# A four-layer conditioned residual kernel: the layers' warm-up matmuls left out, with other orders of the steps on all five engines

## What was changed

`FILL` becomes empty: its 138 warm-up matmuls (60 in layer 1, 56 in layer 2, 22 in layer 3) are gone, and those written by hand in `once` and `cond` stay. All five lists of `ORDER` are others. Two explicit waits are added to v and coh1 on TensorE, since these steps can now come ahead of or without the q or k that used to wait for the same events. No arithmetic of a step is changed. The list of the tensor engine is shown whole, those of vector and scalar are cut.

```diff
--- before.py
+++ after.py
@@ -44,53 +44,50 @@
 
 ORDER = {
     "tensor": """
-        1.0:ortho 1.0:rank 1.0:cond 1.0:turn 1.1:mix 1.1:cond 1.0:xT 1.1:xT 1.0:q 1.0:k 1.0:v 1.1:q 1.1:v 1.1:k 1.0:smax:0-15
-        1.1:smax:0-1 1.0:probs:0-7 1.1:smax:2-5 1.0:probs:8-9 1.0:pv:0-1 1.0:probs:10-15 1.1:smax:6-9 1.0:pv:2-3 1.1:smax:10-15
-        1.1:probs:0-1 1.0:wo 1.1:probs:2-9 1.0:yT 1.1:pv:0-1 1.1:probs:10-13 1.0:ffn:0-1 1.1:probs:14-15 1.0:ffn:2-7 1.1:pv:2-3
-        1.0:down:0-5 1.1:wo 1.0:down:6-7 2.0:xT 1.1:yT 2.0:q 2.0:v 2.0:coh1 2.0:k 2.0:coh2 1.1:ffn:0 2.0:sumv 1.1:ffn:1 1.1:down:0
-        1.1:ffn:2-3 2.0:smax:0-3 1.1:down:1-3 2.0:smax:4-9 1.1:ffn:4-5 2.0:smax:10-11 1.1:ffn:6-7 1.1:down:4 2.0:probs:0-3 1.1:down:5
-        2.0:probs:4-7 2.0:smax:12-13 1.1:down:6-7 2.0:pv:0 2.1:xT 2.0:pv:1 2.0:smax:14-15 2.1:q 2.1:v 2.1:coh1 2.1:k 2.0:probs:8-9
-        2.1:coh2 2.1:sumv 2.0:probs:10-15 2.1:smax:0-3 2.0:pv:2-3 2.1:smax:4-13 2.0:wo 2.1:smax:14-15 2.1:probs:0-7 3.0:xT 3.0:mod
-        2.1:probs:8-9 2.1:pv:0-1 2.1:probs:10-15 3.0:q 3.0:k 2.1:pv:2-3 3.0:v 2.1:wo 3.0:smax:0-3 3.1:mod 3.0:smax:4-7 3.1:xT
-        3.0:smax:8-9 3.1:q 3.1:k 3.1:v 3.0:smax:10-15 3.0:probs:0-7 3.1:smax:0-7 3.0:pv:0-1 3.0:probs:8-11 3.1:smax:8-9 3.0:probs:12-15
-        3.1:smax:10-13 3.1:probs:0-1 3.1:smax:14-15 3.0:pv:2-3 3.1:probs:2-7 3.0:wo 3.1:probs:8-9 3.1:pv:0-1 3.1:probs:10-15 3.1:pv:2-3
-        3.1:wo""",
+        1.0:ortho 1.0:rank 1.0:cond 1.0:turn 1.1:mix 1.0:xT 1.1:cond 1.0:q 1.0:k 1.1:xT 1.0:v 1.1:q 1.1:k 1.0:smax:0-13 1.1:v
+        1.0:smax:14-15 1.0:probs:0-3 1.1:smax:0-1 1.0:probs:4-5 1.1:smax:2-3 1.0:probs:6-7 1.1:smax:4-9 1.0:probs:8-9 1.0:pv:0-1
+        1.0:probs:10-11 1.1:smax:10-11 1.0:probs:12-13 1.1:smax:12-13 1.0:probs:14-15 1.1:smax:14-15 1.0:pv:2-3 1.1:probs:0-7 1.0:wo
+        1.1:pv:0-1 1.1:probs:8-11 1.0:yT 1.1:probs:12-15 1.1:pv:2 1.0:ffn:0-1 1.1:pv:3 1.0:ffn:2-3 1.0:down:0 1.0:ffn:4 1.1:wo
+        1.0:ffn:5 1.0:down:1 1.0:ffn:6-7 1.0:down:2-7 2.0:xT 1.1:yT 2.0:q 2.0:k 1.1:ffn:0-5 1.1:down:0-1 2.0:smax:0-3 1.1:down:2-3
+        2.0:smax:4-9 1.1:ffn:6-7 1.1:down:4-5 2.0:smax:10-11 1.1:down:6 2.0:smax:12-13 1.1:down:7 2.0:probs:0-3 2.0:smax:14-15
+        2.1:xT 2.0:v 2.1:q 2.0:probs:4-5 2.1:k 2.0:probs:6-7 2.0:coh1 2.0:probs:8-11 2.0:pv:0 2.0:probs:12-13 2.0:pv:1
+        2.0:probs:14-15 2.0:coh2 2.1:smax:0-3 2.0:pv:2-3 2.0:sumv 2.1:smax:4-7 2.1:coh1 2.1:v 2.1:smax:8-9 2.0:wo 2.1:smax:10-15
+        2.1:coh2 3.0:xT 2.1:probs:0-7 3.0:q 3.0:k 2.1:probs:8-11 2.1:pv:0 2.1:probs:12-13 2.1:pv:1 2.1:probs:14-15 2.1:pv:2 2.1:sumv
+        2.1:pv:3 3.0:smax:0-3 3.0:v 3.0:smax:4-5 2.1:wo 3.0:smax:6-11 3.1:xT 3.0:mod 3.1:q 3.1:k 3.0:probs:0-3 3.0:smax:12-15
+        3.0:probs:4-7 3.1:v 3.1:smax:0-3 3.0:pv:0-1 3.0:probs:8-9 3.1:smax:4-7 3.0:probs:10-13 3.1:smax:8-11 3.0:probs:14-15
+        3.1:smax:12-13 3.1:mod 3.1:smax:14-15 3.1:probs:0-1 3.0:pv:2 3.1:probs:2-3 3.0:pv:3 3.1:probs:4-11 3.1:pv:0 3.1:probs:12-15
+        3.1:pv:1-3 3.0:wo 3.1:wo""",
     "vector": """
-        1.0:top 1.0:ortho 1.0:shares 1.0:cond 1.0:xn 1.1:cond 1.1:xn 1.0:xT 1.1:xT 1.0:q 1.0:k 1.1:q 1.1:k 1.0:smax:0-8 1.0:neg:0
-        1.0:smax:9-15 1.1:smax:0 1.0:neg:1 1.1:smax:1-5 1.0:pv:1 1.0:rz:0 1.0:norm:0 1.1:smax:6-8 1.1:neg:0 1.1:smax:9 1.0:pv:3
-        1.1:smax:10 1.0:rz:1 1.1:smax:11 1.0:norm:1 1.1:smax:12 1.0:oT 1.1:smax:13-15 1.1:neg:1 1.0:wo 1.0:yn 1.0:yT 1.1:pv:1 1.1:rz:0
-        1.1:norm:0 1.0:ffn:0-3 1.1:pv:3 1.1:rz:1 1.0:ffn:4-5 1.1:norm:1 1.0:ffn:6 1.1:oT 1.0:ffn:7 1.1:wo 1.0:down:7 1.1:yn 2.0:xT
-        1.1:yT 2.0:q 2.0:k 2.0:coh3 1.1:ffn:0-2 2.0:smax:0 1.1:ffn:3 2.0:smax:1-8 2.0:neg:0 2.0:smax:9-11 1.1:ffn:4-7 2.0:smax:12-13
-        1.1:down:7 2.1:xT 2.0:pv:1 2.0:smax:14-15 2.0:rz:0 2.0:neg:1 2.0:norm:0 2.1:q 2.1:k 2.1:coh3 2.1:smax:0-3 2.0:pv:3 2.1:smax:4
...
+        1.0:top 1.0:ortho 1.0:shares 1.0:cond 1.0:xn 1.1:cond 1.0:xT 1.1:xn 1.0:q 1.0:k 1.1:xT 1.1:q 1.1:k 1.0:smax:0-8 1.0:neg:0
+        1.0:smax:9-15 1.0:neg:1 1.1:smax:0-9 1.1:neg:0 1.0:pv:1 1.1:smax:10-15 1.0:rz:0 1.0:norm:0 1.0:pv:3 1.0:rz:1 1.0:norm:1
+        1.0:oT 1.1:neg:1 1.0:wo 1.1:pv:1 1.0:yn 1.0:yT 1.0:ffn:0 1.1:pv:3 1.1:rz:0-1 1.0:ffn:1-2 1.1:norm:0-1 1.1:oT 1.0:ffn:3-4
+        1.1:wo 1.0:ffn:5-7 1.1:yn 1.0:down:7 2.0:xT 1.1:yT 2.0:q 2.0:k 1.1:ffn:0-5 2.0:smax:0-8 2.0:neg:0 2.0:smax:9 1.1:ffn:6-7
+        2.0:smax:10-13 1.1:down:7 2.0:smax:14-15 2.1:xT 2.0:neg:1 2.1:q 2.1:k 2.0:pv:1 2.1:smax:0 2.0:coh3 2.1:smax:1-3 2.0:pv:3
+        2.0:rz:0-1 2.0:norm:0-1 2.1:smax:4-6 2.0:oT 2.1:smax:7-8 2.1:neg:0 2.1:smax:9-15 3.0:xT 2.1:neg:1 2.1:coh3 3.0:q 3.0:k
...
     "scalar": """
-        1.0:top 1.0:rank 1.0:turn 1.0:squares 1.1:mix 1.1:squares 1.0:xT 1.1:xT 1.0:q 1.0:k 1.0:v 1.1:q 2.0:split 1.1:k 1.1:v
-        1.0:probs:0-15 1.1:probs:0-2 1.0:wo 1.1:probs:3-9 1.0:yT 1.1:probs:10-13 1.0:ffn:0-1 1.1:probs:14-15 1.0:ffn:2-7 1.1:wo 2.0:xT
-        1.1:yT 2.0:q 2.0:v 2.0:coh1 2.0:k 2.0:coh2 1.1:ffn:0 2.0:sumv 1.1:ffn:1-7 2.0:probs:0-7 2.1:xT 2.1:q 2.1:v 3.0:split 2.1:coh1
...
+        1.0:top 1.0:rank 1.0:squares 1.0:turn 1.1:mix 1.0:xT 1.1:squares 1.0:q 1.0:k 1.1:xT 1.1:q 1.1:k 1.0:v 1.1:v 2.0:split
+        1.0:probs:0-15 1.1:probs:0-7 1.0:wo 1.1:probs:8-11 1.0:yT 1.1:probs:12-14 1.0:ffn:0 1.1:probs:15 1.0:ffn:1-6 1.1:wo
+        1.0:ffn:7 2.0:xT 1.1:yT 2.0:q 2.0:k 1.1:ffn:0-7 2.0:probs:0-3 2.1:xT 2.1:q 2.0:v 2.0:probs:4 2.1:k 2.0:probs:5-7 2.0:coh1
...
     "gpsimd": """
-        1.0:squares 1.1:squares 2.0:split 1.0:yn 1.1:yn 2.0:v 2.0:vsum 2.0:field 2.1:v 2.1:vsum 3.0:split 2.1:field 2.0:norm:1 2.0:wo
-        3.0:mod 2.1:norm:1 2.1:wo 3.1:mod 3.0:cap:0-2 3.0:cap:8-10 3.1:cap:0-2 3.0:squares 3.1:cap:8-10 3.0:resid 3.1:squares""",
+        1.0:squares 1.1:squares 1.0:yn 1.1:yn 2.0:split 2.0:v 2.0:vsum 2.0:field 2.0:norm:1 2.0:wo 3.0:split 2.1:v 2.1:vsum
+        2.1:field 2.1:norm:1 2.1:wo 3.0:cap:0-2 3.0:cap:8-10 3.1:cap:0-2 3.0:mod 3.1:mod 3.1:cap:8-10 3.0:squares 3.1:squares
+        3.0:resid""",
     "sync": """
-        1.0:stack:0-1 1.1:stack:0-1 1.0:max:0-1 1.1:max:0-1 3.0:load 2.0:stack:0-1 2.0:max:0-1 2.1:stack:0-1 2.1:max:0-1 3.0:stack:0-1
-        3.0:max:0 3.1:stack:0-1 3.0:max:1 3.1:max:0-1 3.0:resid 3.1:resid""",
+        1.0:stack:0-1 1.1:stack:0-1 1.0:max:0-1 1.1:max:0-1 2.0:stack:0-1 2.0:max:0-1 2.1:stack:0-1 3.0:load 2.1:max:0-1
+        3.0:stack:0-1 3.0:max:0 3.1:stack:0-1 3.0:max:1 3.1:max:0-1 3.0:resid 3.1:resid""",
 }
 
 
 
 FILL = {
-    (1, 'probs', 0, 1): 4, (1, 'probs', 4, 0): 3, (1, 'probs', 8, 1): 4, (1, 'pv', 1, 1): 12, (1, 'pv', 2, 0): 1, (1, 'pv', 3, 0):
-    6, (1, 'q', 0, 0): 1, (1, 'smax', 0, 0): 6, (1, 'smax', 0, 1): 2, (1, 'smax', 4, 0): 8, (1, 'smax', 6, 0): 1, (1, 'smax', 8, 0):
-    2, (1, 'smax', 10, 0): 2, (1, 'smax', 12, 0): 2, (1, 'smax', 14, 0): 3, (1, 'wo', 0, 0): 1, (1, 'xT', 0, 1): 2, (2, 'probs', 8,
-    0): 8, (2, 'probs', 8, 1): 4, (2, 'pv', 1, 0): 6, (2, 'pv', 1, 1): 4, (2, 'pv', 3, 1): 14, (2, 'q', 0, 0): 1, (2, 'smax', 0, 1):
-    3, (2, 'smax', 10, 1): 2, (2, 'smax', 12, 1): 2, (2, 'wo', 0, 1): 8, (2, 'xT', 0, 0): 4, (3, 'probs', 0, 0): 1, (3, 'probs', 2,
-    0): 2, (3, 'pv', 1, 1): 2, (3, 'pv', 2, 1): 7, (3, 'q', 0, 1): 2, (3, 'smax', 6, 0): 1, (3, 'smax', 8, 1): 1, (3, 'wo', 0, 1): 6}
+}
 
 ONCE = ("turn", "ortho", "top", "shares")
 FI = 0.3 * 0.7
@@ -1339,9 +1336,14 @@
                     if what == "v":
 
                         bank = head.wait_free(pe, n, b, "v")
+                        pe.wait_ge(*L.xt.at(b, 2))
+                        if n > 1:
+                            pe.wait_ge(s_lo, later_split[n, "w_in"])
                         in_parts(of, x_lo[n].at(b, 1), lambda part, *rest: tokens_first(bank, w_in[part][:, 2], *rest)).then_inc(head.sem, 1)
                     if what == "coh1":
                         bank = head.wait_free(pe, n, b, "coh1")
+                        pe.wait_ge(*L.xt.at(b, 2))
+                        pe.wait_ge(s_lo, later_split[n, "w_in"])
                         in_parts(of, x_lo[n].at(b, 1), lambda part, *rest: outputs_first(bank, w_in[part][:, 3], *rest)).then_inc(head.sem, 1)
                     if what == "coh2":
```

More of the change, by code:

```diff
@@ L55 @@
-        3.0:smax:8-9 3.1:q 3.1:k 3.1:v 3.0:smax:10-15 3.0:probs:0-7 3.1:smax:0-7 3.0:pv:0-1 3.0:probs:8-11 3.1:smax:8-9 3.0:probs:12-15
-        3.1:smax:10-13 3.1:probs:0-1 3.1:smax:14-15 3.0:pv:2-3 3.1:probs:2-7 3.0:wo 3.1:probs:8-9 3.1:pv:0-1 3.1:probs:10-15 3.1:pv:2-3
-        3.1:wo""",
-    "vector": """
-        1.0:top 1.0:ortho 1.0:shares 1.0:cond 1.0:xn 1.1:cond 1.1:xn 1.0:xT 1.1:xT 1.0:q 1.0:k 1.1:q 1.1:k 1.0:smax:0-8 1.0:neg:0
-        1.0:smax:9-15 1.1:smax:0 1.0:neg:1 1.1:smax:1-5 1.0:pv:1 1.0:rz:0 1.0:norm:0 1.1:smax:6-8 1.1:neg:0 1.1:smax:9 1.0:pv:3
-        1.1:smax:10 1.0:rz:1 1.1:smax:11 1.0:norm:1 1.1:smax:12 1.0:oT 1.1:smax:13-15 1.1:neg:1 1.0:wo 1.0:yn 1.0:yT 1.1:pv:1 1.1:rz:0
-        1.1:norm:0 1.0:ffn:0-3 1.1:pv:3 1.1:rz:1 1.0:ffn:4-5 1.1:norm:1 1.0:ffn:6 1.1:oT 1.0:ffn:7 1.1:wo 1.0:down:7 1.1:yn 2.0:xT
```

(25 more changed lines are left out.)

## What the kernel has to compute

```python
def L0(x, spectral_coeff, rank_coeff, input_basis, mode_to_rank, output_basis):
    mtr = _orthogonalize_mode_to_rank(mode_to_rank)      # Cholesky of a 64 x 64 gram
    proj = einsum('bsd,kd->bsk', x, input_basis) * spectral_coeff[:, None, :]
    hidden = einsum('bsk,kr->bsr', proj, mtr) * rank_coeff[:, None, :]
    return einsum('bsr,ro->bso', hidden, output_basis)

def L1(x, t, ...):
    x = x + attention(tc_rmsnorm(x, t, g1, b1), Wq, Wk, Wv, Wo)     # 16 heads of 16
    return x + swiglu(tc_rmsnorm(x, t, g2, b2), gate_w, hid_w, out_w)   # hidden 1024

def L2(x, c, ...):
    q, k, v = x @ Wqkv.T + bqkv
    attn = softmax(q k^T / 4)
    coh = sigmoid(tanh(concat(x, c) @ Wc1.T + bc1) @ Wc2.T + bc2)   # per token and head
    mod = attn * coh[..., None]
    mod = mod / (mod.sum(-1) + 1e-8)
    fa = softmax(fp @ pe.T)                 # fp: layernorm of a small MLP of c
    mod = (1 - fi) * mod + fi * fa
    return (mod @ v) @ Wout.T + bout

def L3(x, mask, c, ...):
    scores = where(mask, -inf, q k^T / 4)
    out = (softmax(scores) @ v) @ Wo.T
    xn = out / rms(out) * rms_scale
    shift, sc = split(silu(c) @ Wc.T + bc)
    return xn * (1 + sc) + shift

def reference(x, cond_256, cond_64, mask, ...):      # x: 16 x 256 x 256
    x = x + L0(x, cond_256, cond_64, ...)
    x = x + L1(x, cond_256, ...)
    x = x + L2(x, cond_256, ...)
    x = x + L3(x, mask, cond_256, ...)
    return x
```

## Where the time went without the edit

| | |
|---|---|
| median of 2 runs | 302.25 us (301.14 to 303.36) |
| profiled execution, its own time | 299.3 us |
| span of the slowest core in it (core 2) | 297.2 us (the cores: 289.2 to 297.2 us) |
| granted TensorE clock, core 2 | 0.917 (the cores: 0.894 to 0.933) |
| PE busy | 230.7 us, 78% |
| PEld busy | 155.1 us, 52% |
| DVE busy | 187.7 us, 63% |
| ACT busy | 118.2 us, 40% |
| POOL busy | 62.5 us, 21% |
| share of the chain that ended last | PE 51%, DVE 25%, ACT 7%, issue 6%, POOL 5%, DMA 4% |

### Its profile

How to read it: one execution, slowest core, us unless ns; L and a number is a source line. 1 busy time by engine, 2 the same in 40 slices (tenths; PEclk the granted TensorE clock), 3 DMA queues, 4 the chain that set the end, 5 groups by cost and what they waited for, 6 DMA issues and landing times.

```text
span 297.2 us, 4905 instructions; the slowest of 8 cores (289.2 to 297.2 us)
## 1 busy us (share of the span) xinstructions
PE 230.7 (78%) x1607; PEld 155.1 (52%) x1607; DVE 187.7 (63%) x885; ACT 118.2 (40%) x257; POOL 62.5 (21%) x87
## 2 busy tenths in 40 slices
PE   0008969737898588779998999998789988789971
PEld 0007344314693244539886988684365656444530
DVE  2999189965327945926175369462973579998322
ACT  1002772303632244286115411529039222775721
POOL 8600100021106000020002500037111130444521
PEclk9999977957599957979999999999869999997998
DMA  3799950000083000030001500014000503100011
GB/s 74 146 146 272 310 184 1 2 1 1 1 302 124 1 1 2 2 109 0 2 0 35 214 0 4 0 61 154 2 1 4 213 0 145 72 2 3 0 37 35
DMA packets 10751, 19.82 MB, mean 67 GB/s; under 512 B 2208, under 2 KB 4324, under 8 KB 10214
## 3 DMA queue, kind: packets, MB, share of 16 engines
q1 hardware_dynamic: 10726, 19.51, 21.4%
HBM read 9.45 MB, written 0.52 MB: 34 GB/s over the span
## 4 chain that ended last, share of the span: by engine, by line
PE 51%; DVE 25%; ACT 7%; issue 6%; POOL 5%; DMA 4%; SPq 0%; ACTq 0%; POOLq 0%; DVEq 0%
PE bank L1443 8%; DVE rowmax L672 7%; PE bank L1400 6%; PE bank L1265 6%; PE bank L1238 4%; PE bank L1457 4%; PE bank L1423 4%; PE bank L1383 4%; PE bank L1365 4%; DMA cvec<-in_cond_64t 3%; ACT work L1122 3%; PE bank L1272 2%; DVE raw L530 2%; DVE raw L538 2%; DVE raw L536 2%
## 5 line engine op out<-in xcount | busy, mean ns | idle before, releaser
L1122 ACT ACTIVATE work<-bank 128x512 f32<-128x512 f32 x84 | 43.6, 607 | 28.3 <-PE bank L1383 28.1
L672 DVE TENSOR_REDUCE rowmax<-bank 128x2 f32<-128x512 f32 x64 | 39.8, 673 | 10.9 <-PE bank L1365 10.8
L1238 PE MATMUL bank<-big_k,ident_bf 128*128 128x512 bf16 x103 | 31.6, 422 | 12.5 <-DVE rowmax L672 5.4
L1400 PE MATMUL bank<-work,vp 128*32 128x256 f32 x384 | 26.5, 421 | 1.2 <-ACT work L1145 1.2
L1365 PE MATMUL bank<-ks,qs 63*128 63x256 f32 x192 | 22.5, 331 | 5.4 <-ACT work L1122 3.0
L1383 PE MATMUL bank<-qs,ks 64*128 64x256 f32 x192 | 22.9, 340 | 2.9 <-DVE rowmax L672 1.5
L1365 PEld LDWEIGHTS bank<-ks,qs 63*128 63x128 f32 x192 | 15.1, 196 | 16.8 <-issue 8.2
L1383 PEld LDWEIGHTS bank<-qs,ks 64*128 64x128 f32 x192 | 15.6, 208 | 15.6 <-issue 10.8
L669 DVE CUSTOM_DVE_ANT_0 c1t<-bank,big_q 128x256 bf16<-128x256 f32 x64 | 22.8, 420 | 0.0
L1238 PEld LDWEIGHTS bank<-big_k,ident_bf 128*128 128x128 bf16 x103 | 9.0, 103 | 24.4 <-DVE rowmax L672 6.2
L691 DVE STREAM_TRANSPOSE raw<-bank 128x512 f32<-128x512 f32 x12 | 8.5, 711 | 15.4 <-PE bank L1400 15.4
(11 more groups left out here) (248 smaller groups left out, 488.6 us busy)
## 6 DMA issues: line engine op xcount, KB each, us to landing
qs<-parts SPq DMA_DIRECT2D x18, 256.0 KB, 2.5
ks<-parts SPq DMA_DIRECT2D x18, 256.0 KB, 2.5
staged_in<-in_w_in SPq DMA_DIRECT2D x2, 768.0 KB, 8.3
parts<-in_w_gate SPq DMA_DIRECT2D x1, 1024.0 KB, 14.4
parts<-in_w_hid SPq DMA_DIRECT2D x1, 1024.0 KB, 16.0
w_down<-in_w_down SPq DMA_DIRECT2D x1, 1024.0 KB, 16.5
staged_in<-in_w_in SPq DMA_DIRECT2D x1, 1024.0 KB, 5.4
w_out<-in_w_out SPq DMA_DIRECT2D x3, 256.0 KB, 14.7
```

The lines of the kernel that those rows point to most:

```text
L672: a = dve.tensor_reduce(tops.rearrange("p (t a) -> p t a", a=1), bank[:, :].rearrange("p (t s) -> p t s", t=TC), AX, ALU.max)
L1122: act.activation(tile, scores, ACT.Exp, scale=HD ** -0.5).then_inc(L.probs.of(b), 1)
L1238: pe.matmul(bank[:, :], ident_bf[:], big_k[:, :, :].rearrange("p c s -> p (c s)"), start=True, stop=True)
L1400: m = pe.matmul(pv_bank[HW * i:HW * (i + 1), (k % 2) * S:(k % 2 + 1) * S], of.vp[:, c, DC * (j % HALF) + j // HALF, :], probs_tile(n, b, j ...
```

## Expected

From about 82 us on, the prediction took the kernel as bound in turns by VectorE and TensorE. 302.25 - 7 (products) + 10 (clock) - 1 (orders) gave about 304 us, range 294 to 314 us.

## Measured

Faster: a run takes 8.0% less time than it did.

The kernel after takes 275.82 us (median of 11 runs, 273.33 to 288.46) where the kernel before, with all its runs beside it, takes 300.65 us (median of 10, 297.19 to 305.15). The ratio is 0.9204, with a 95% interval of 0.916 to 0.9249: it is 8% faster. The highest time, 288.46 us, is an execution in which four cores had a granted clock of only 0.78 to 0.83; the ratio is without such executions. The prediction was 304 us, in a range of 294 to 314 us.

A forecast was written before the change was run, and what follows sets the result against it.

The forecast's parts named there:

- the new orders at 1 us of gain: All layers: fewer heads of the two batches interleaved, v and coherence products later, some gaps closed; 1 us gained net.
- 7 us back for the products: Warm-ups on the chain of waits: at most 9.5 us return, part turning into plain waiting, so 7 us counted.
- 10 us lost through the clock: Layers 1 and 2 above all: three or four more slow-clock stretches of some 8 us, about 10 us together.
- 138 products: Three layers from about 82 us on: 138 warm-up products of 512 columns go, most run while TensorE would have waited.
- Where VectorE's reductions bound the stretch a slow clock costs little: Stretches bound by VectorE, such as the first scores, 92 to 104 us: a slow clock costs little; no separate size.
- twice as long: Stretches at clock 0.50 (1.2 GHz): TensorE's real products, held back to back, take twice as long.
- The other side: Slow stretches fall where VectorE binds, costing 3 us; 9.5 us return, orders give 2: 294 us; over 2% faster: chance 0.27.

## Looking back

### Why the prediction was wrong

**The main cause of the outcome.** The kernel became 25 us faster because of the new orders of the steps and not because the warm-ups are gone. With the old orders and the warm-ups left out it took 309.19 us, with the new orders and the warm-ups left in 278.38 us, where the kernel before beside them took 302.46 us (300.65 us beside the kernel after, which took 275.82).

**The step that failed.** The prediction set the new orders at 1 us of gain, read from the diff by eye ("interleave fewer heads, move v and the coherence products later and close some gaps"). They are worth 24.1 us with the warm-ups in place and 33.4 us without (309.19 to 275.82 us). I had named the right move and not priced it. The trace of before had the price for part of it: TensorE was full in one stretch and waiting in the next, and what moves from the first to the second comes off the first at its whole length. In layer 2 this was measured: with v and the coherence products put back into the full stretch, 4.07 us of products made it 4.0 us longer. On core 2 of the kernel before, from the first transposes of batch 0 in layer 2 to those of batch 1, and from there to layer 3 (length; PE, PEld, DVE, ACT, POOL busy; clock):

```profile
157.90:192.40 34.50, 32.59 (x258) 28.30 (x257) 21.58 (x45) 13.26 (x31) 5.91 (x7) 1.00 0.13 47
192.40:222.30 29.90, 25.73 (x207) 17.57 (x203) 19.35 (x48) 11.77 (x25) 10.38 (x8) 0.89 0.15 54
```

In the second of them 15 of the 207 products are warm-ups. TensorE's timeline there, where it does warm-ups and waits for VectorE:

```profile
200.24 1.90 PE L1238 MATMUL bank<-big_k,ident_bf 128*128 128x512 bf16 x8
...
212.47 0.59 PE L1238 MATMUL bank<-big_k,ident_bf 128*128 128x512 bf16 x2 [0.99 <-DVE rowmax L672]
213.00 0.50 PE L1365 MATMUL bank<-ks,qs 63*128 63x256 f32 x4
214.00 1.01 PE L1238 MATMUL bank<-big_k,ident_bf 128*128 128x512 bf16 x2 [0.50 <-DVE rowmax L672]
```

In the kernel after the products of coh1 and v of batch 1 lie between the scores in just that place:

```profile
193.57 0.50 PE L1367 MATMUL bank<-ks,qs 63*128 63x256 f32 x4 [0.35 <-DVE rowmax L669]
194.10 0.74 PE L1262 MATMUL bank<-in_hi,w_in_hi 128*128 128x256 f32 x4
194.68 0.64 PE L1262 MATMUL bank<-in_hi,w_in_lo 128*128 128x256 f32 x4
...
195.63 0.63 PE L1269 MATMUL bank<-w_in_hi,in_hi 128*128 128x256 f32 x4
```

The real work does there what the warm-ups did: it bridges TensorE's wait for the row maxima, keeps the clock at 1.00 through the stretch (0.89 before, and 0.89 again when these products are moved back), and is work that had to be done anyway. The Trainium skill, in "Perfetto Trace Analysis", section "Optimization Strategy", says that where the most contended engine changes over a kernel, interleaving those regimes may help beside tuning each one. This case's runs agree: undoing this placement in layer 2, with the steps of the other engines that go with it, took the kernel after from 275.82 to 286.62 us, some 2 us of it through an operation of VectorE that was held up beside one of GpSimd.

**How far that goes.** With q, k and v of layer 1 all ahead of the scores as before, with v and the coherence products of layer 2 early and with v of layer 3 early, all three at once, the new kernel took 294.53 us. So 18.7 of the 33.4 us come back, about half; by the layers' time in the traces it is 17.8 of 34.9 us. Some 2 us of these belong to an accident of that kernel, a VectorE operation of 0.49 us that took 2.2 to 2.6 us beside a GpSimd one. The other 14.7 us, up to the 309.19 us of the old orders without warm-ups, are by subtraction those of the remaining changes, the interleaving of scores, exponentials, products with v and feed-forward steps above all; no run isolates them, and their cause is not shown. How large the rest is in layer 1 can be seen: from its first transposes to those of layer 2 the new orders save 10.5 us (85.0 to 74.5 us, both without warm-ups), and putting the steps ahead of the first scores back costs only 3.5 of these.

**In layer 1 the new order acts through VectorE.** In the kernel before VectorE's first reductions began 17.2 us after the first transposes (91.47 against 74.3 us on core 2), behind the last eviction of k of batch 1:

```profile
90.86 0.69 DVE L650 TENSOR_TENSOR parts<-bank,parts 128x512 fp32r<-128x512 f32 x1 [4.02 <-ACT parts L1089]
91.47 5.67 DVE L672 TENSOR_REDUCE rowmax<-bank 128x2 f32<-128x512 f32 x9
```

In the kernel after, where q and k of batch 0 come ahead of the transposes of batch 1, and v of batch 1 behind most of the scores, it took 13.4 us (87.80 against 74.4 us):

```profile
87.19 0.69 DVE L647 TENSOR_TENSOR parts<-bank,parts 128x512 fp32r<-128x512 f32 x1 [0.73 <-ACT parts L1086]
87.80 2.47 DVE L669 TENSOR_REDUCE rowmax<-bank 128x2 f32<-128x512 f32 x4
```

VectorE is busy for 11.7 of the next 12 us in both, so an earlier start of it is an earlier end of the stretch: with the steps ahead of the first scores put back alone it began 18.4 us after the transposes, and the stretch to layer 2 grew by 3.5 us.

**The terms of the warm-ups.** The prediction counted 7 us back for the products and 10 us lost through the clock, 3 us net. In the old orders the net was 6.7 us lost (302.46 to 309.19), with the clock at 0.824 to 0.866 over the cores where it had been 0.894 to 0.933: the sign was right, the size half of what it was. It didn't carry over to the new orders: there the layers took 203.4 us with the warm-ups and 199.4 without. In layer 2 it can be read by stretch: up to the transposes of batch 1 the warm-ups still gained 1.1 us (27.5 against 28.6 us, with the clock at 1.00 instead of 0.94), and in the next one, where v and the coherence products now fill the waits, they cost 2.6 us (27.5 against 24.9 us, at 1.00 in both). The prediction had no term for that, since it priced the two parts of the change each by itself on the old schedule. How much of the net is products and how much clock was not measured. The prediction also took the table at its word, 138 products; 94 were run.

**The clause that held.** "Where VectorE's reductions bound the stretch a slow clock costs little": in the kernel after the clock is 0.50 from 96 to 104 us, a pair of heads takes TensorE 0.79 us there instead of 0.50 (not twice as long, as the prediction had it), and VectorE, at about 1.2 us a pair, is still busy 6.87 of the 8 us (core 6). So at most 1.1 us can be lost to the clock there.

**The other side, as the prediction put it,** ended at 294 us, with 2 us for the orders. Its reasons weren't the ones that acted: it wanted a gain of 6.5 us from leaving the warm-ups out, which in the old orders cost 6.7 us instead, and its 2 us for the orders was smaller than the measured 24.1 us by more than ten times. The range was built around the warm-ups, the part that moves the time least.

### What to carry to other kernels

Where one engine is full in one stretch and waits for another engine in the next, list the work in the first stretch that nobody needs until later (here v, needed only by the products with the probabilities, and the coherence products, needed only by the scaling behind those): moved into the waits it took its whole length off the full stretch here, and the clock stayed up where it landed. Warm-up products in such waits are a sign that real work could stand there; look for it before pricing the warm-ups. And a change of order has to be priced by stretch, from the busy engine's idle time in each, and not as a rest term behind the part that is easier to count.
